# The last block of a recommendation tower: another order, two load queues, and chunks in its tail

**Trace summary.** How to read it: one execution, slowest core, us unless ns; L and a number is a source line. 1 busy time by engine, 2 the same in 40 slices (tenths; PEclk the granted TensorE clock), 3 DMA queues, 4 the chain that set the end, 5 groups by cost and what they waited for, 6 DMA issues and landing times.

```text
span 573.4 us, 18234 instructions
## 1 busy us (share of the span) xinstructions
PE 515.0 (90%) x7515; PEld 397.7 (69%) x7515; DVE 355.3 (62%) x583; ACT 304.0 (53%) x707; POOL 397.0 (69%) x420
## 2 busy tenths in 40 slices
PE   1679899999998999989979999979988998999987
PEld 0545567677776777767748777757766776777776
DVE  6766678566765666646646676746665664666530
ACT  1345746756565555545445555546555554546542
POOL 5777777777777777777777777777777777776000
PEclk9898989999998999989999999989999998999999
DMA  7521331313132231413223141413222131413120
GB/s 223 182 63 30 88 74 26 97 30 92 35 88 39 60 67 28 100 26 90 38 71 60 27 99 27 101 26 88 39 74 53 35 90 28 98 29 82 18 71 2
DMA packets 51749, 37.23 MB, mean 65 GB/s; under 512 B 32529, under 2 KB 41553, under 8 KB 51409
## 3 DMA queue, kind: packets, MB, share of 16 engines
q1 hardware_dynamic: 38066, 22.38, 14.0%
q0 software_dynamic: 13312, 13.66, 12.5%
q10 hardware_dynamic: 288, 0.01, 0.0%
HBM read 27.09 MB, written 8.92 MB: 63 GB/s over the span
## 4 chain that ended last, share of the span: by engine, by line
POOL 62%; issue 20%; PE 15%; DMA 1%; ACT 1%; DVE 1%; ACTq 0%
POOL rows L455 62%; PE head_ps L572 3%; PE u_ps L507 2%; PE head_ps L607 2%; PE y_ps L524 1%; PE z_ps L535 1%; DMA rows<-in_table,idx_all 1%; PE head_ps L546 1%; PE front_ps L483 1%; PE head_ps L547 1%; PE head_ps L550 1%; PE front_ps L475 1%; PE y_ps L521 1%; DMA base_sb<-in_base_c 0%; PE head_ps L614 0%
## 5 line engine op out<-in xcount | busy, mean ns | idle before, releaser
L455 POOL DMA_INDIRECT rows<-in_table,idx_all x416 | 396.8, 954 | 131.5 <-issue 125.9
L954 DVE TENSOR_REDUCE y_sum<-y_sq 128x32 f32<-128x1024 f32 x64 | 78.1, 1220 | 78.1 <-ACT y_sq L762 75.1
L507 PE MATMUL u_ps<-pat,rows_n 128*64 128x192 f32 (+4 forms) x1024 | 85.4, 311 | 6.8 <-DVE rows_n L947 6.5
L507 PEld LDWEIGHTS u_ps<-pat,rows_n 128*64 128x64 f32 x1024 | 72.0, 142 | 18.8 <-DVE rows_n L947 10.6
L961 DVE TENSOR_TENSOR items<-y_ps,y_inv 128x1024 f32<-128x1024 f32 x64 | 78.4, 1224 | 2.2
L745 ACT ACTIVATE row_std<-row_var,eps_sb 128x8 f32<-128x8 f32 (+1 forms) x64 | 19.2, 300 | 109.0 <-DVE row_var L937 97.1
L762 ACT ACTIVATE y_sq<-y_ps 128x1024 f32<-128x1024 f32 x64 | 65.5, 1024 | 20.7 <-PE y_ps L524 19.4
L475 PEld LDWEIGHTS front_ps<-eye_sb,rows 128*128 128x128 f32 x208 | 22.1, 143 | 75.2 <-DMA rows<-in_table,idx_all 46.0
L524 PE MATMUL y_ps<-u_sb,ws_g 64*128 64x512 f32 x256 | 66.6, 597 | 0.0
L475 PE MATMUL front_ps<-eye_sb,rows 128*128 128x128 f32 x208 | 37.6, 295 | 25.8 <-DMA rows<-in_table,idx_all 25.5
L483 PE MATMUL front_ps<-gram,rows_t 128*128 128x128 f32 x416 | 58.6, 280 | 2.0 <-ACT rows_t L739 2.0
(11 more groups left out here) (123 smaller groups left out, 674.2 us busy)
## 6 DMA issues: line engine op xcount, KB each, us to landing
spill<-pair_mem SPq DMA_DIRECT2D x16, 544.0 KB
rows<-in_table,idx_all POOLq DMA_INDIRECT x416
dense_mem<-in_dense SPq DMA_DIRECT2D x4, 512.0 KB, 4.7
dense_sb<-in_dense SPq DMA_DIRECT2D x32, 64.0 KB
head_mem<-in_wl SPq DMA_DIRECT2D x1, 1280.0 KB
w_sb<-in_w SPq DMA_DIRECT2D x1, 1280.0 KB, 6.7
packed<-spill SPq DMA_DIRECT2D x32, 30.0 KB
packed<-spill SPq DMA_DIRECT2D x16, 54.0 KB
```

The lines of the kernel that those rows point to most:

```text
L455: pool.indirect_dma_start(rows[h][:, t, :], None, table, bass.IndirectOffsetOnAxis(ap=idx_all[:, at:at + 1], axis=0)).then_inc(gathered[h] ...
L507: ins = nc.tensor.matmul(u_ps[64 * x:64 * x + 64, (lo - b0) * PROJ:(hi - b0) * PROJ], rows_n[:, ch * CHUNK_TILES + t, :], pat[:, t, lo - t ...
L954: V.tensor_reduce(out=y_sum[:], in_=y_sq[:], axis=AX, op=ALU.add).then_inc(y_summed, 1)
```

**Starting point.**

- median of three runs: 575.96 us (575.14 to 576.35)
- profiled execution: 575.24 us, span 573.4 us
- busy share of the span: TensorE 90%, GpSimd 69%, VectorE 62%, ScalarE 53%
- chain that ended last: GpSimd's gathers (L455) 62%, issue 20%, TensorE 15%
- TensorE's granted clock, each stretch from 500 us to the end: 1.00

**Reference program.**

```python
y = layer_norm(jnp.einsum('bnd,ed->bne', sparse_t, Ws), gs, bs)
y = jnp.einsum('bne,pn->bep', y, Wsi)
y = jnp.swapaxes(layer_norm(y, gsi, bsi), 1, 2)
T = jnp.concatenate([x[:, None, :], y], axis=1)
Z = jnp.einsum('bnd,bmd->bnm', T, T)
out = layer_norm(Z[:, TRIL_I, TRIL_J] @ Wl.T, gl, bl)   # 528 -> 512, 384 used
...
h = jnp.concatenate([z, r_dense_t], axis=1)             # 384 + 256
h = jnp.maximum(h @ W_top1 + b_top1, 0.0)               # 512
h = jnp.maximum(h @ W_top2 + b_top2, 0.0)               # 256
y = h @ W_top3
```

**Modification.** Only the code behind the loop differs, and the place of two loads in SyncE's order. TensorE runs o of block 15 ahead of block 14's last layer, with no fillers; the dense part of block 15's first layer is split around them, in PSUM banks that are free by then. Block 15's last four pieces are issued by ScalarE, one after each first-layer activation of block 14. In block 15 the scaling, the transposes and the copies go by 128 columns, and the rest of the first layer goes by input chunk, with the four output chunks inside. `dense_sb` is loaded ahead of the store of the pairs.

```diff
-WARM = 8
+ACT_LOADS = 4
...
+        h1_final = [z_ps[:, 0:HALF], head_ps[:, 1, 0:HALF], u_ps[:, 0:HALF], front_ps[:, 0:HALF]]
+        turn_final = [y_ps[:, 0, 0:HALF], y_ps[:, 1, 0:HALF], y_ps[:, 0, HALF:2 * HALF]]
...
             def repack(k):
 
-                sp.wait_ge(pairs_done, 4 * k + 4)
-                wait(sp, packed_low, 2 * k)
-                store_pairs(sp, k)
-                sp.wait_ge(spilled, 16 * k + 16)
-                load_pieces(sp, k)
-                load_columns(sp, k)
                 wait(sp, h1_done, 4 * k - 4)
                 for m in range(D_CH):
                     load(head_in[k % 2], by_group(dense_sb[k % 2][:, m, :]),
                          of_block(dense[:, m, k // 2 * BODY:k // 2 * BODY + BODY], k))
+                sp.wait_ge(pairs_done, 4 * k + 4)
+                store_pairs(sp, k)
+                wait(sp, packed_low, 2 * k)
+                sp.wait_ge(spilled, 16 * k + 16)
+                load_pieces(sp, k, PIECES[:-ACT_LOADS] if k == FINAL else PIECES)
+                load_columns(sp, k)
...
+            def turn_in_parts():
+
+                for m in range(Z_CH):
+                    pe.wait_ge(o_scaled, FINAL + m + 1)
+                    if m == 2:
+                        pe.wait_ge(zn_done, FINAL + 1)
+                    nc.tensor.transpose(turn_final[m], o_sb[:, m * P:(m + 1) * P], eye_sb[:]).then_inc(z_turned, 1)
...
+            def h1_dense_final(chunks):
+
+                pe.wait_ge(head_in[FINAL % 2], 32 * (FINAL // 2 + 1))
+                pe.wait_ge(pairs_done, UNITS * BLOCKS)
+                for c in chunks:
+                    if c == 1:
+                        pe.wait_ge(h2_relu, 2 * FINAL)
+                    for m in range(D_CH):
+                        nc.tensor.matmul(h1_final[c], w1_sb[:, Z_CH + m, c * P:(c + 1) * P],
+                                         dense_sb[FINAL % 2][:, m, :], start=(m == 0), stop=False)
+
+            def h1_rest_final():
+
+                for m in range(Z_CH):
+                    pe.wait_ge(zn_done, FINAL + m + 1)
+                    for c in range(4):
+                        ins = nc.tensor.matmul(h1_final[c], w1_sb[:, m, c * P:(c + 1) * P], z_sb[:, m, :],
+                                               start=False, stop=(m == Z_CH - 1))
+                        if m == Z_CH - 1:
+                            ins.then_inc(h1_done, 1)
...
             passes(pe, body)
-            head_rest(head_early, head_late, keep_warm)
+            i, o = divmod(FINAL, 2)
+            z_turn(i, o - 1)
+            for c in range(4):
+                h1_mm(i, o - 1, c)
+            h2_mm(i, o - 1)
+            h1_dense_final((0,))
+            o_mm(i, o, 0)
+            o_mm(i, o, 1)
+            yo_mm(i, o - 1)
+            h1_dense_final((2, 3, 1))
+            turn_in_parts()
+            h1_rest_final()
+            h2_mm(i, o)
+            yo_mm(i, o)
...
+                if is_final(i, o + 1):
+                    if c == 0:
+                        act.wait_ge(spilled, 16 * FINAL + 16)
+                        act.wait_ge(packed_low, 2 * FINAL)
+                    load_pieces(act, FINAL, PIECES[c - ACT_LOADS:][:1])
...
             z_copy(UNITS * BLOCKS - 1, 1, BLK_SLOTS - 1)
-            head_rest(head_early, head_late, lambda: None)
+            i, o = divmod(FINAL, 2)
+            z_put(i, o - 1)
+            for c in range(4):
+                h1_act(i, o - 1, c)
+            h2_act(i, o - 1, (0,))
+            packed_high_f(i, o, 0)
+            packed_high_f(i, o, 1)
+            h2_act(i, o - 1, (1,))
+            o_square(i, o)
+            yo_copy(i, o - 1)
+            z_put(i, o)
+            for c in range(4):
+                h1_act(i, o, c)
+            h2_act(i, o)
+            yo_copy(i, o)
...
+                if is_final(i, o):
+                    for m in range(Z_CH):
+                        cols = slice(m * P, (m + 1) * P)
+                        V.tensor_scalar(o_sb[:, cols], o_ps[:, cols], o_inv[:, 0:1], None, ALU.mult).then_inc(o_scaled, 1)
```

More of the change, by code:

```diff
@@ L342, in head_slots @@
                     step(i, o)
[L344 to L355, removed]
         def room(k):
@@ L363, in store_pairs, with load_pieces @@
             eng.dma_start(room(k).rearrange("j p q n -> (j p) q n"), pairs[k % 2]).then_inc(spilled, 16)
-        def load_pieces(eng, k):
-            for p0, n, q0, nq, step0, row0 in PIECES:
+        def load_pieces(eng, k, pieces):
+            for p0, n, q0, nq, step0, row0 in pieces:
                 eng.dma_start(packed[row0:row0 + n, :, step0:step0 + nq, :].rearrange("p j s n -> p j (s n)"),
@@ L566, in z_turn, with h1_part @@
                 ins.then_inc(z_turned, 1)
-            def h1_part(o, c, parts, fresh=True):
+            def h1_part(o, c, parts):
                 for n in parts:
@@ L572, in h1_part @@
                     ins = nc.tensor.matmul(h1_place(c), w1_sb[:, m, c * P:(c + 1) * P], x,
-                                           start=(n == 0 and fresh), stop=(n == Z_CH + D_CH - 1), skip_group_check=True)
+                                           start=(n == 0), stop=(n == Z_CH + D_CH - 1))
                 return ins
@@ L581, in dense_wait @@
                     pe.wait_ge(w1_scaled, 1)
[L583 to L587, removed]
+            def h1_dense_final(chunks):
[15 more added lines that the diff above has]
+                            ins.then_inc(h1_done, 1)
             def h1_mm(i, o, c):
-                if c == 0 and not is_final(i, o):
+                if c == 0:
                     dense_wait(i, o)
@@ L594, in h1_mm @@
                     pe.wait_ge(h1_relu, 8 * i + (4 * o + c - 1))
-                if not is_final(i, o):
-                    h1_part(o, c, range(D_CH))
+                h1_part(o, c, range(D_CH))
                 if c == 0:
@@ L601, in h2_mm @@
             def h2_mm(i, o):
-                pe.wait_ge(h1_relu, 8 * i + (4 * o + 3))
+                if is_final(i, o):
+                    pe.wait_ge(yo_copied, FINAL)
+                else:
+                    pe.wait_ge(h1_relu, 8 * i + (4 * o + 3))
                 for c in range(H2_CH):
                     for m in range(4):
-                        if c == 0 and m == 3:
-                            pe.wait_ge(h1_relu, 8 * i + 4 * (o + 1))
+                        if c == 0 and (m == 3 or is_final(i, o)):
+                            pe.wait_ge(h1_relu, 8 * i + (4 * o + m + 1))
                         ins = nc.tensor.matmul(h2_place(c), w2_sb[:, m, c * P:(c + 1) * P], h1_sb[:, m, :],
@@ L799, in z_put @@
             def z_put(i, o):
+                if is_final(i, o):
+                    for m in range(Z_CH):
+                        act.wait_ge(z_turned, FINAL + m + 1)
+                        nc.scalar.activation(z_sb[:, m, :], turn_final[m], ACT.Copy).then_inc(zn_done, 1)
+                    return
                 act.wait_ge(z_turned, 2 * i + (o + 1))
@@ L804, in h1_act, with h2_act @@
                 act.wait_ge(h1_done, 8 * i + (4 * o + c + 1))
-                nc.scalar.activation(h1_sb[:, c, :], h1_place(c), ACT.Relu, bias=b1f[:, c:c + 1]).then_inc(h1_relu, 1)
-            def h2_act(i, o):
-                for c in range(H2_CH):
+                src = h1_final[c] if is_final(i, o) else h1_place(c)
+                nc.scalar.activation(h1_sb[:, c, :], src, ACT.Relu, bias=b1f[:, c:c + 1]).then_inc(h1_relu, 1)
+                if is_final(i, o + 1):
+                    if c == 0:
+                        act.wait_ge(spilled, 16 * FINAL + 16)
+                        act.wait_ge(packed_low, 2 * FINAL)
+                    load_pieces(act, FINAL, PIECES[c - ACT_LOADS:][:1])
+            def h2_act(i, o, chunks=range(H2_CH)):
+                for c in chunks:
                     act.wait_ge(h2_done, 4 * i + (2 * o + c + 1))
@@ L973, in o_scale @@
                 dve.wait_ge(o_invd, 2 * i + (o + 1))
-                V.tensor_scalar(o_sb, o_ps[:, 0:DIMS_IN_USE], o_inv[:, 0:1], None, ALU.mult).then_inc(o_scaled, 1)
+                if is_final(i, o):
+                    for m in range(Z_CH):
+                        cols = slice(m * P, (m + 1) * P)
+                        V.tensor_scalar(o_sb[:, cols], o_ps[:, cols], o_inv[:, 0:1], None, ALU.mult).then_inc(o_scaled, 1)
+                else:
+                    V.tensor_scalar(o_sb, o_ps[:, 0:DIMS_IN_USE], o_inv[:, 0:1], None, ALU.mult).then_inc(o_scaled, 1)
             x_proj = head_ps[:, 0, :]
@@ L1155, in _ @@
             passes(dve, body)
-            head_rest(head_early, head_late, lambda: None)
+            i, o = divmod(FINAL, 2)
+            packed_low_f(i, o, 0)
+            packed_low_f(i, o, 1)
+            o_scale(i, o)
 def kernel(**inputs):
```

**Outcome.** The kernel needs nearly the same time, 0.38% less.

The changed kernel took 573.56 us (median of 12 runs, 572.43 to 576.01) against 575.87 us (12 runs, 575.00 to 576.94): ratio 0.9962, 95% interval 0.995 to 0.9975. That is 0.38%, or 2.2 us, less (2.3 us between the medians).

A forecast was written before the change was run, and what follows sets the result against it. GpSimd's gathers were taken to pace the loop, so only the last 30 us would change: 2.0 us from o's earlier start plus 0.2 from chunks made 2.2, from 575.96 to 573.8 us, range 572.7 to 574.8.

The forecast's parts named there:

- one jump of o's start: Start of block 15's o matmuls, behind the loop: near 557.0 instead of 559.05, 2.0 us gained, 2.4 at most.
- The data's arrival: Block 15's pairs coming back: SyncE finishes 1.5 us sooner, its data in at 556.1; everything in at 556.5 after ScalarE's last piece.
- O's own time: Block 15's o matmuls: they keep their 3.5 us after the earlier start.
- The chunks: Block 15's scaling and first layer: the layer starts 0.3 to 0.5 us sooner, but only 0.1 to 0.2 us is gained.
- the row of activations: End of block 15's first layer: four activations of 0.37 us stand in a row before the second layer can close.
- the 0.2 in the sum: Gain counted for block 15's scaling and first layer, added to 2.0 us for o's start.
- The feared other side: Tail without fillers: TensorE idles before o, its clock drops, some 6 us of matmuls double, 580 us; chance of slower 0.04.

**Why the prediction came out right, and where its terms were off.**

**The main cause.** The kernel went from 575.87 to 573.56 us; 573.8 was predicted. The main cause is that o, the projection of the last block's pairs, starts 1.98 us sooner after these pairs are stored: 7.75 us instead of 9.73. It ends 1.75 us sooner, the stages behind it save another 0.37 us, and counted from that store the whole tail is 2.11 us shorter.

**What held o back, in order.** The prediction treated fillers, loads and order as one jump of o's start. The runs showed three limits behind one another. With the eight filler matmuls alone removed, o started at 8.80, because the loaded data could be split into their high and low part only at 8.24; the tail gained 0.69 us. With a second load queue as well but block 14's last layer still first, the data were no longer what was waited for: ScalarE split at 8.05, right behind its copy of that layer, and 0.21 us more was gained. With the new order as well, the split came at 7.19, and 0.90 us more was gained (the order came with other PSUM banks and earlier dense loads, which no run takes apart). The new order without the second queue left o's start at 8.87, no better than the missing fillers alone. So queue and order are worth 1.11 us together, and 0.21 and nothing apart.

**The data's arrival.** The prediction took four issues of 0.37 us off SyncE and put the data in at 7.2 us after the store, held by ScalarE's own last piece. Measured: the split at 7.19, released by that piece. The path was right; that the number fits so well is in part luck. The prediction had the piece go out 5.8 us after the store and land 1.4 us later; it went out at 5.21 and took 1.95. SyncE's issues ended 5.53 us after the store instead of 6.88. The Trainium skill, "DMA: Bandwidth & Descriptors", section "Issuing engines are not separate DMA queues", says that issuing from several engines saves only the time to issue. The trace agrees: the split came 1.06 us sooner where SyncE's issues ended 1.35 us sooner.

**O's own time.** The prediction had o keep its 3.5 us. It took 3.74, and 3.74 to 3.76 in all four other runs without the fillers. Behind the fillers its first matmul added 0.23 us to the chain; after a wait it took 0.47 to 0.48. So the start of o brought 1.98 us, its end 1.75: this term was 0.25 us too high.

**The chunks** (block 15's scaling, transposes, copies and first layer by 128 columns). The prediction let the first layer start 0.3 to 0.5 us sooner and took most of that back, down to 0.1 to 0.2 us, because four activations of 0.37 us would stand in a row before the second layer could close. Between the start of the scaling and the end of the second layer 0.37 us was saved (6.65 to 6.28), and with the chunks alone undone the tail lost 0.31 us. The earlier start came as expected: the layer's first matmul started 1.48 us after the scaling did, instead of 1.80. The step that failed is the row of activations: they start 0.25 to 0.27 us apart, not 0.37, and the second layer grew by only 0.11 us (1.85 to 1.96). The Trainium skill, "ScalarE: Activation LUTs", section "What ACT_TABLE_LOAD costs", says that back-to-back activations overlap by about 93 ns; in this trace it was 0.10 to 0.12 us. The prediction also did not count that the layer itself would be shorter, 2.84 us from its first matmul to its end instead of 3.00 (2.95 with the chunks undone). This term was 0.17 us too low against the 0.2 in the sum, the one for o 0.25 too high: they nearly cancel, so the closeness of the sum is in part luck.

**The clock.** The feared other side, TensorE's granted clock at the lower level for want of fillers, did not come. In the changed kernel TensorE waited only 0.29 us ahead of o, and the granted clock was 1.00, the upper level, in each stretch from 500 us to the end. It was 1.00 too where the wait was longer: 1.09 us with the fillers alone left out, and 1.55 us in the changed kernel with a single load queue.

**What to carry to other kernels.**

When several things hold one instruction back, taking any one away shows only the distance to the next; here a second load queue gave 0.21 us until ScalarE's place for the split was freed, and 1.11 us together with it. Before moving transfers to another queue, look at what the engine that consumes the data is doing when they would arrive. And where run times scatter by 2 to 4 us, read a change of 1 us from the trace, counted from an instruction that the change leaves alone.

**What was not expected of the hardware.**

- After a wait, the first o matmul of 512 columns counted 0.47 to 0.48 us on the chain against 0.23 in the stream, and the first group of six records of the first layer 0.94 us against 0.67, at a granted clock of 1.00. Most of this is overlap that the first one lacks: in the stream o's matmuls last 0.39 to 0.40 us each and start 0.23 us apart, and the layer's records last about 0.28 us and start 0.11 apart.
- Issuing a load took ScalarE 0.27 to 0.30 us, and 0.59 us for its first one behind the wait for the store; SyncE took 1.89 us for five. In block 14's first layer the wait and the first issue moved the second activation by 0.56 us (553.34 - 549.97 against 552.13 - 549.32), yet the layer's 36 records on the chain grew only from 4.29 to 4.44 us.
- Cutting one scaling of 384 columns into three of 128 made it longer, 0.87 us for 0.62; it still paid, as the first layer began 1.48 us after the start of the scaling (564.23 - 562.75) instead of 1.80 (565.64 - 563.84).
- The end of the loop wanders: in the six profiled executions the store was issued between 549.32 and 551.71 us, in both the old and the new order. This is more than the whole gain.
